# Issuing the value products of two key tiles together in both attentions of a two-layer model

**Profiler page.** The page is one execution under the profiler, slowest core; times in us unless marked ns, Lnnn a source line. Parts: engine busy times, 40 slices in busy tenths (PEclk is TensorE's granted clock), DMA queues, the critical chain, the costliest instruction groups (busy, mean ns, idle before and its releaser), DMA issues. The chain is left out here.

```text
span 3129.5 us, 49429 instructions
## 1 busy us (share of the span) xinstructions
PE 2517.5 (80%) x17595; PEld 1608.3 (51%) x17597; DVE 1592.7 (51%) x2953; ACT 1287.3 (41%) x2751; POOL 482.1 (15%) x552
## 2 busy tenths in 40 slices
PE   4674999999965099898992959999999999983285
PEld 2341444444435098797992615555555555543253
DVE  4586666666624111111115567766776776715533
ACT  0341655555532032222221515655655665650032
POOL 7341000000002511111110000000000000001443
PEclk6785999999985599999996969999999999995577
DMA  4246433333201413322223573223223223005345
GB/s 113 82 138 138 71 63 63 64 65 63 42 9 48 141 59 101 113 90 84 89 86 115 182 155 56 37 38 65 37 40 63 38 42 62 17 12 119 95 152 186
DMA packets 216522, 252.79 MB, mean 81 GB/s; under 512 B 38412, under 2 KB 166748, under 8 KB 216149
## 3 DMA queue, kind: packets, MB, share of 16 engines
q1 hardware_dynamic: 175414, 171.57, 24.9%
q0 software_dynamic: 19872, 44.49, 4.4%
q10 hardware_dynamic: 20992, 33.56, 3.1%
HBM read 278.48 MB, written 88.00 MB: 117 GB/s over the span
## 5 line engine op out<-in xcount | busy, mean ns | idle before, releaser
L1047 ACT ACTIVATE attn_prob<-attn_ps_scores_and_out 128x512 f32<-128x512 f32 (+3 forms) x1792 | 883.2, 554 | 716.9 <-PE attn_ps_scores_and_out L970 318.2
L779 DVE CUSTOM_DVE_ANT_0 attn_junk<-attn_ps_aux,all_bias_strip 128x1024 bf16<-128x1024 f32 x512 | 617.2, 1224 | 218.5 <-PE attn_ps_aux L757 213.6
L757 PE MATMUL attn_ps_aux<-attn_k_rows,attn_q_rows 96*128 96x512 bf16 (+3 forms) x1792 | 529.9, 377 | 108.0 <-DMA attn_k_rows<-qk_parts 69.4
L960 PE MATMUL attn_ps_scores_and_out<-attn_q_rows,attn_k_rows 122*128 122x512 bf16 (+4 forms) x1792 | 584.0, 365 | 13.9 <-ACT attn_prob L1047 8.3
L773 DVE TENSOR_REDUCE attn_mx<-attn_ps_aux 128x1 f32<-128x640 f32 (+6 forms) x352 | 355.1, 1026 | 136.8 <-PE attn_ps_aux L760 132.6
L970 PE MATMUL attn_ps_scores_and_out<-all_band,all_ident_r 128*128 128x192 f32 (+2 forms) x1280 | 340.5, 360 | 0.0
L757 PEld LDWEIGHTS attn_ps_aux<-attn_k_rows,attn_q_rows 96*128 96x128 bf16 x1792 | 133.5, 100 | 396.1 <-issue 123.3
L1513 ACT ACTIVATE experts_hidden<-experts_ps_hidden,kept_b 128x128 f32<-128x128 f32 x576 | 164.4, 369 | 359.5 <-PE experts_ps_hidden L1459 359.4
L1459 PE MATMUL experts_ps_hidden<-experts_xT_tile,experts_w 128*128 128x128 f32 x2304 | 276.1, 279 | 24.6 <-DMA experts_w<-L_ffn_W 23.4
L1459 PEld LDWEIGHTS experts_ps_hidden<-experts_xT_tile,experts_w 128*128 128x128 f32 x2304 | 273.3, 195 | 33.0 <-DMA experts_w<-L_ffn_W 29.1
L970 PEld LDWEIGHTS attn_ps_scores_and_out<-all_band,all_ident_r 128*128 128x128 f32 x1280 | 245.0, 193 | 72.1 <-issue 0.8
(11 more groups left out here) (240 smaller groups left out, 2574.6 us busy)
## 6 DMA issues: line engine op xcount, KB each, us to landing
experts_w<-L_ffn_W ACTq DMA_DIRECT2D x144, 1024.0 KB
qk_parts<-proj_part SPq DMA_DIRECT2D x192, 128.0 KB, 2.3
attn_q_rows<-qk_parts SPq DMA_DIRECT2D x192, 128.0 KB, 4.1
attn_k_rows<-qk_parts SPq DMA_DIRECT2D x192, 128.0 KB, 6.5
v_rows<-proj_v_stage SPq DMA_DIRECT2D x16, 1024.0 KB, 4.8
attn_v<-v_rows SPq DMA_DIRECT2D x32, 512.0 KB, 8.1
combine_y_rows<-y_rows SPq DMA_DIRECT2D x24, 512.0 KB, 7.9
experts_x_tile<-x_rows SPq DMA_DIRECT2D x72, 128.5 KB, 2.1
```

Of the source, the lines that this page charges most:

```text
L757: mm = pe.matmul(cols[:, h, k0:k1], qst[g % G][0:PROD, j + h, qt * P:(qt + 1) * P], kst[g % G][0:PROD, j + h, k0:k1], start=True, stop=True)
L779: dve.tensor_tensor_reduce(junk[:, n % 4, :], bank, t.bias_strip[:, at:at + S], 1.0, NEG, ALU.add, ALU.max, mx[:, g % 2, c:c + 1]).then_in ...
L960: mm = pe.matmul(bank, kst[g % G][0:KS, j, kt * P:(kt + 1) * P], qst[g % G][0:KS, j, q0:q1], start=True, stop=True)
L1047: act.activation(prob[:, n % PROB_SLOTS, at:512], psS[:, n % S_SLOTS, at:512], ACT.Exp).then_inc(probs_ready, 1)
```

**Timings so far.**

| | before |
|---|---|
| median of 3 runs | 3,125.11 us (3,117.57 to 3,132.90) |
| profiled execution: time, span | 3,131.19 us, 3,129.5 us |
| TensorE matmul busy, of the span | 2,517.5 us (80%) |
| VectorE busy | 1,592.7 us (51%) |
| ScalarE busy | 1,287.3 us (41%) |
| stretch 330 to 860 us (attention 0): TensorE, VectorE, ScalarE busy | 491.05, 348.64, 299.01 us of 530 |
| stretch 1,850 to 2,900 us (attention 1 and what follows): the same | 979.13, 695.88, 569.39 us of 1,050 |
| granted TensorE clock in these stretches, share of full speed | 0.97, 0.94 |

**Task.**

```python
# layer 0: rotary q, k; causal
scores = einsum('bhqd,bhkd->bhqk', q, k) * scale
attn = softmax(where(causal, scores, -inf));  out = einsum('bhqk,bhkd->bhqd', attn, v)
# layer 1: a bias that depends on the clipped distance of key and query
scores = einsum('bhqd,bhkd->bhqk', Q, K) / sqrt(hd) + sigmoid(et_gate) * tp + is_gate
attn = softmax(scores);  context = matmul(attn, V)
```

**Patch.** The list of pieces is built in another way: a step's pv is no longer put into each following step. In every second step the two preceding steps' pvs are put there, one behind the other, and the last two come at the end. The loops behind it, which spread the max jobs over the pieces, stay as they are.

```diff
         for p, (g, r, kt) in enumerate(places):
             for u in range(UNITS):
                 pieces.append(("score", g, r, kt, u))
-                if u == UNITS - 2 and p:
-                    pieces.append(("pv", *places[p - 1]))
-        pieces.append(("pv", *places[-1]))
+                if u == UNITS - 2 and p and p % 2 == 0:
+                    pieces += [("pv", *places[p - 2]), ("pv", *places[p - 1])]
+        pieces += [("pv", *places[-2]), ("pv", *places[-1])]
```

**Effect.** Slower: a run takes 0.8% more time than it did.

| | before | after |
|---|---|---|
| median (6 runs each) | 3,127.55 us | 3,150.91 us |
| ratio, 95% interval | | 1.008 (1.0063 to 1.0097) |
| profiled execution: time, span | 3,131.19, 3,129.5 us | 3,149.03, 3,147.3 us |
| TensorE matmul busy | 2,517.5 us | 2,545.8 us |
| ScalarE busy | 1,287.3 us | 1,256.1 us |

A forecast was written before the change was run, and what follows sets the result against it. The prediction took TensorE to bound both attentions. Its terms, 36 us in attention 1 plus about 45 in attention 0 minus 6 for joined pairs, summed to 75 us more; it forecast 3,195 us, range 3,145 to 3,240.

The forecast's parts named there:

- TensorE bounds both attentions and hardly waits for ScalarE: Both attentions, before the change: TensorE is the bound; in attention 0 it waits for ScalarE 5.8 us in 24 waits.
- Pairs cost 45 us in attention 0: Attention 0, 96 pairs: 0.4 to 0.6 us lost per pair, narrow tiles included, about 45 us.
- Pairs cost 36 us in attention 1: Attention 1, 128 pairs: ScalarE idles, then eight scores wait for exponentials; 0.28 us lost per pair, 36 us.
- the exponentials were priced at 0.55 us each: Run of eight scores: the eighth waits for the fifth exponential, 0.4 + 5 x 0.55 + 0.18 = 3.3 us.
- Most pairs stay split; about 24 joined ones save 6 us: Value runs: max jobs split most pairs; about 24 of 224 are joined, mainly in the last groups, minus 6 us.
- If all pairs ran joined with the slots feeding ScalarE as before, 56 us would go: Strongest way to faster, all 224 pairs: 0.25 us saved each, 3,069 us; chance of over 0.5% faster 0.08.

**Why the prediction named the side and missed the size.**

The forecast was 3,195 us, 70 above the kernel before, though its terms add up to 75; 23 came, with 3,150.91 us just inside its range. The kernel got slower mainly because TensorE now waits for ScalarE: with two value steps close together ScalarE runs dry behind three score slots and then has to do eight exponentials in a row. It got slower by only 23 us because the same delay removed an older stall in attention 0 that was worth 44 us. With this stall out of the way on both sides, pairs cost 71 us, and 50 of these went when each exponential was cut to a quarter. That 71 is close to 75 is in part luck: attention 1 cost 15 us less than reckoned, attention 0 holds 5.6 us of waits that belong to the later placing of three pieces, and 4 us lie outside both. Point by point:

- *TensorE bounds both attentions and hardly waits for ScalarE.* True of ScalarE, 5.8 us. This is the step that failed, by what it left out: it put TensorE's waits for VectorE at nothing and added the pairs' cost in full. In the same stretch (330 to 860 us, attention 0) TensorE waited 30.4 us for VectorE, 16 times. In 13 of these VectorE had stood at the normalisation until the inverted row sums had come back, in 3 at the reciprocal until the row sums had landed; after eight of them TensorE's granted clock fell from 2.4 to 1.2 GHz for over 3 us. Placing the reciprocal, normalisation and output products of attention 0 one step later, without any pairs, took 44 us off (3,079.29 against 3,123.59 us); with pairs it took off nothing (3,150.73 against 3,150.91). So the 44 us were there to be won, and the change had won them by being slower elsewhere: the inverted sums take about 6.6 us from the start of the reciprocal, and VectorE came to the normalisation after 5.9 to 6.7 us instead of 4.5 to 5.8. The transfer of the row sums, ahead of the reciprocal, also landed sooner, in 2.5 us as the median instead of 6.8. Why was not tested; it is issued about 4 us behind the last key loads in the group looked at, against 1.5 before. By the page "DMA: Bandwidth & Descriptors", section "Issuing engines are not separate DMA queues", transfers from different engines share the same 16 DMA engines, as the Trainium skill has it. The two landing times go with that but do not show it.
- *Pairs cost 45 us in attention 0.* With the old stall taken away on both sides, value products spanned 600.8 us with pairs and 554.7 without: 46 us, of which 5.6 are waits for the normalisation that only the later placing has. The mechanism is shown for most of it: with exponentials a quarter as long the cost fell to 18 us. Of these 18, 9.8 us are waits of the same kind; the rest stays open.
- *Pairs cost 36 us in attention 1.* They cost 17.5 in the changed kernel and 21 with the stall of attention 0 away. With short exponentials the cost turned into a gain of 4.5 us, so the mechanism is right and the size was off by about half. One term is known to be mis-sized: the exponentials were priced at 0.55 us each, and eight in a row took 4.18 us, of which the first takes about 0.60, so one more costs 0.51. Five of them are 0.2 us shorter than reckoned, by estimate 26 us over 128 pairs. That would leave only 10 us, so other terms were too small; which ones stays open.
- *Most pairs stay split; about 24 joined ones save 6 us.* The splitting holds: a transpose or a max job stands between the two runs in the stretch shown, and 18 of 224 pairs are joined. Where they are, 32 value matmuls took 1.87 us against about 2.11 for two runs of 16, so some 4 us are saved, by estimate. The page "TensorEngine Tiling (Array Packing)", section "Key Properties", in the Trainium skill, says that a change of tiling mode drains TensorE. The 0.24 us that a joined pair saves go with that but do not show the drain.
- *If all pairs ran joined with the slots feeding ScalarE as before, 56 us would go.* With all pairs joined, the kernel took 3,157.96 us, no less than the 3,150.91 with split pairs: TensorE's waits for VectorE rose from 0.5 to 31.7 us in attention 0 and from 0.7 to 13.2 in attention 1. So the max jobs that stand between the runs let VectorE keep up. The slots did not feed ScalarE as before there, so the condition of this sentence as a whole was not tried.

**What to carry to other kernels.**

When a change slows an engine down on purpose or by the way, look in the list of waits for every wait that this delay will cover, and not only for those that it makes: here 16 waits for another engine, with half clock behind eight of them, hid about two thirds of the cost. Follow each wait to its root: TensorE waited for VectorE, and VectorE for a transfer. And a fine interleaving of engines with small buffers was worth more here than the switch that it costs: a saved switch was 0.24 us, while three slots of 0.5 us cannot bridge two runs of 1 us with the jobs between them. A wait found while explaining a loss can be the gain: moving three small pieces one step later made the kernel before 1.4% faster.

**What the hardware showed that was not expected.**

A stop of TensorE of only 1.65 us was followed, about half a microsecond after it had started again, by three stretches of 1 us at half clock. The length of a stop alone did not decide this: in the kernel before, stops of 2.14, 2.30 and 2.36 us in the same attention were followed by none. The value run that fell into those three stretches took 1.86 us from its start to the next work instead of about 1.0. Exponentials of 128x512 that stand in line start about 0.5 us apart although one alone takes 0.60.
